# Three buffers for GpSimd's differences, and a later place for ScalarE's convolution copy in a pipelined graph layer

**Profiler page.** One profiled execution on the slowest core, in us unless ns is written; L12 is line 12 of the kernel. 1 busy time (PEld: TensorE's weight loads), 2 busy tenths in 40 slices (PEclk: granted clock), 3 DMA queues, 4 the chain that ended last, 5 costly groups with the idle time before them and its releaser, 6 DMA issues.

```text
span 441.2 us, 18173 instructions; the slowest of 8 cores (431.3 to 441.2 us)
## 1 busy us (share of the span) xinstructions
PE 341.1 (77%) x8045; PEld 196.1 (44%) x8045; DVE 301.5 (68%) x879; ACT 263.4 (60%) x500; POOL 179.8 (41%) x201
## 2 busy tenths in 40 slices
PE   0221069788888889987997967988998879998996
PEld 0221058645445445443595434554454433434443
DVE  5989998447899879996604525787877755646263
ACT  2137163338999889996412465998999982115241
POOL 2065040246766767751003545676776610102000
PEclk9999999989999989998999868998999999999997
DMA  6300123740000000000235995000000000005030
GB/s 124 97 0 3 28 74 58 133 126 4 4 4 4 3 4 3 5 4 1 36 65 161 311 299 188 5 4 4 4 4 4 29 1 1 0 1 192 1 97 6
DMA packets 15438, 23.11 MB, mean 52 GB/s; under 512 B 4128, under 2 KB 7680, under 8 KB 15360
## 3 DMA queue, kind: packets, MB, share of 16 engines
q1 hardware_dynamic: 13552, 20.60, 16.9%
q10 hardware_dynamic: 1808, 1.35, 1.5%
HBM read 19.77 MB, written 0.08 MB: 45 GB/s over the span
## 4 chain that ended last, share of the span: by engine, by line
PE 44%; DVE 23%; ACT 11%; issue 10%; POOL 8%; DMA 2%; SPq 0%; DVEq 0%; ACTq 0%; POOLq 0%
PE weighed_ps L891 5%; PE conv_ps L981 5%; POOL work L488 4%; PE conv_ps L880 4%; PE scores_ps L928 4%; PE conv_ps L991 4%; PE turned_ps L940 4%; PE weighed_ps L1074 3%; PE weighed_ps L965 3%; ACT work L697 3%; ACT work L661 3%; POOL work L506 2%; DVE rr_own L1526 2%; DVE work L1545 2%; DVE w_qkv L1320 2%
## 5 line engine op out<-in xcount | busy, mean ns | idle before, releaser
L488 POOL TENSOR_TENSOR work<-work 128x480 f16<-128x480 f32 (+1 forms) x88 | 89.8, 1041 | 60.7 <-DVE work L1454 57.6
L697 ACT ACTIVATE work<-weighed_ps 64x480 f32<-64x480 f32 (+1 forms) x176 | 98.3, 558 | 19.2 <-PE weighed_ps L965 17.9
L506 POOL TENSOR_TENSOR work<-work 128x512 f16<-128x512 f32 (+1 forms) x44 | 51.2, 1164 | 83.3 <-ACT work L661 83.3
L981 PE MATMUL conv_ps<-work,w_nb 128*128 128x480 f32 (+1 forms) x88 | 49.4, 646 | 12.8 <-ACT work L715 12.3
L647 ACT ACTIVATE work<-turned_ps 128x1024 f16<-128x1024 f16 (+1 forms) x44 | 44.6, 1014 | 18.3 <-PE turned_ps L940 17.2
L1516 DVE TENSOR_REDUCE mx<-scores_ps 128x16 f32<-128x192 f32 (+1 forms) x44 | 15.5, 353 | 55.2 <-PE scores_ps L928 55.1
L991 PE MATMUL conv_ps<-work,w_nb 128*128 128x480 f32 (+1 forms) x88 | 48.2, 630 | 0.0
L928 PE MATMUL scores_ps<-work 64*32 64x12 f16 x2816 | 34.6, 166 | 12.3 <-issue 12.3
L965 PEld LDWEIGHTS weighed_ps<-work 30*128 30x128 f16 x2784 | 26.4, 94 | 30.7 <-issue 30.6
L928 PEld LDWEIGHTS scores_ps<-work 64*32 64x32 f16 x2816 | 24.9, 91 | 26.7 <-issue 19.4
L467 POOL TENSOR_SCALAR w_qkv<-work,kcol 128x896 bf16<-128x896 f32 (+2 forms) x8 | 19.7, 2477 | 39.6 <-DVE kcol L1308 22.3
(11 more groups left out here) (273 smaller groups left out, 578.5 us busy)
## 6 DMA issues: line engine op xcount, KB each, us to landing
w_qkv<-w_q SPq DMA_DIRECT2D x2, 2048.0 KB, 19.6
marks_area<-w_o SPq DMA_DIRECT2D x2, 2048.0 KB, 24.0
work<-key_scratch SPq DMA_DIRECT2D x4, 512.0 KB, 5.7
work<-feats SPq DMA_DIRECT2D x32, 64.0 KB, 2.4
w_up_area<-w_a SPq DMA_DIRECT2D x1, 2048.0 KB, 11.2
w_qkv<-w_a SPq DMA_DIRECT2D x1, 2048.0 KB, 9.3
w_qkv<-w_k SPq DMA_DIRECT2D x1, 1024.0 KB, 8.5
w_qkv<-w_v SPq DMA_DIRECT2D x1, 1024.0 KB, 11.9
```

The source lines that it names most:

```text
L488: pool.tensor_tensor(over(G["d"][:, slot, g, 32 * first:], [[32, GROUPS - first], [K, GROUP], [1, K]]), over(G["sorted_t"][:, 0, g, at:], ...
L506: pool.tensor_tensor(G["a_lo"][:, 1 - par, blocks], G["et"][:, 1 - par, blocks], G["a_hi"][:, 1 - par, blocks], ALU.subtract).then_inc(wei ...
L697: ins = act.activation(over(G["u"][rows, par, q, :], [[ROWS, STRIPS], [ROWS * STRIPS, tiles(t)], [1, ROWS]]), over(weighed_ps[rows, 0, c0: ...
L981: pe.matmul(to, w_nb[:, L, 0, :], G["u"][:, par, 0, 0:n * K], start=True, stop=False)
```

**Starting point.**

- median of 3 runs: 438.85 us (437.86 to 439.46)
- profiled execution: 443.02 us, span of the slowest core 441.2 us
- TensorE busy (matmul): 341.1 us, 77% of the span
- VectorE busy: 301.5 us, 68%
- ScalarE busy: 263.4 us, 60%
- GpSimd busy: 179.8 us, 41%
- ScalarE L697 (weighed sums, u_out): 98.3 us in 176 pieces of 558 ns
- ScalarE L715 (conv_out): 23.5 us in 42 pieces of 560 ns
- idle of TensorE before L981, mostly for L715: 12.8 us

**Reference program.**

```python
# per layer; 4 curve orders, k = 10 neighbours in a window around each point
gf = concat([center, neigh - center])              # differences to the neighbours
x16 = allf.reshape(B * N, k, total).astype(float16)
qh = x16.reshape(B * N, k, nheads, 64)
scores = einsum('bihd,bjhd->bhij', qh, qh) / 8
attn = softmax(scores)
out = einsum('bhij,bjhd->bihd', attn, qh)          # weighed sums
fused = out @ W_lin.T + b_lin
h = einsum('oc,bnkc->bonk', W_conv, fused)         # convolution
h = lrelu(instance_norm(h, (2, 3))).max(axis=-1)
```

**Modification.** The difference tile has three slots in place of two. GpSimd calls `differences(0)` and `differences(1)` ahead of the loop, and in each step the low half of the weights first and then `differences(t + 2)`; its wait on `scores_ready` reaches one step further back. TensorE reads slot `t % 3`. In the second layer GpSimd's first differences and VectorE's first points wait for all scores of the layer before. On ScalarE `conv_out` stands first in the step, for block t-4, where it stood between the rounding and the second half of `u_out`, for block t-3. TensorE's order of work is unchanged.

```diff
+SLOTS = 3
-                      ("d", (2, PAIRS, GROUPS * 32), F16), ("e", (2, TILES * HEADS, 32), F32),
+                      ("d", (SLOTS, PAIRS, GROUPS * 32), F16), ("e", (2, TILES * HEADS, 32), F32),
...
-                def differences(t, slot, b):
-                    if base + t >= 2:
-
-                        pool.wait_ge(scores_ready, base + t - 1)
+                def differences(t):
+                    slot = t % SLOTS
+                    if base + t >= SLOTS:
+
+                        pool.wait_ge(scores_ready, base + t - SLOTS + 1 if t else base)
...
                 def step(t, par, b):
-                    if t + 1 < ALL_STEPS:
-                        differences(t + 1, 1 - par, b)
                     if 1 <= t <= ALL_STEPS:
...
                         pool.tensor_tensor(G["a_lo"][:, 1 - par, blocks], G["et"][:, 1 - par, blocks], G["a_hi"][:, 1 - par, blocks],
                                            ALU.subtract).then_inc(weights_low, 1)
-
-                differences(0, 0, None)
+                    if t + 2 < ALL_STEPS:
+                        differences(t + 2)
+
+                differences(0)
+                differences(1)
                 steps(pool, step)
...
                 def step(t, par, b):
+                    if t >= 4:
+                        conv_out(t - 4)
                     if t < ALL_STEPS:
                         turned_out(t)
...
                     if 1 <= t < ALL_STEPS:
                         rounded(t - 1, (t - 1) % 2)
-                    if 3 <= t <= ALL_STEPS + 2:
-                        conv_out(t - 3)
                     if 2 <= t <= ALL_STEPS + 1:
                         u_out(t - 2, t % 2, 1)
...
                 if L:
-                    dve.wait_ge(scores_ready, base - 1)
+                    dve.wait_ge(scores_ready, base)
```

More of the change, by code:

```diff
@@ L206, in program @@
         rr_own = sb("rr_own", [P, 2, TILES * HEADS, GROUP], F32)
-        after_rows = B * PAIRS * (S_WIDTH + NPAD) + PAIRS * GROUPS * 32 + 2 * TILES * HEADS * 32 - B * METHODS * N
+        after_rows = B * PAIRS * (S_WIDTH + NPAD) + SLOTS * PAIRS * GROUPS * 16 + 2 * TILES * HEADS * 32 - B * METHODS * N
         plan_rank = [("rows", (B * METHODS, N), F32), ("for_d_and_e", (after_rows,), F32), ("cblk", (3, SPLIT), F32),
@@ L928, in head_scores @@
                                     ins = pe.matmul(scores_ps[32 * g:32 * g + 32, par, o0:o0 + WINDOW],
-                                                    G["d"][rows, par, q, c0:c0 + 32], G["d"][rows, par, q, c0 + 32 - WINDOW:c0 + 32],
+                                                    G["d"][rows, t % SLOTS, q, c0:c0 + 32], G["d"][rows, t % SLOTS, q, c0 + 32 - WINDOW:c0 + 32],
                                                     start=False, stop=True, tile_position=(HEAD * hh, 32 * g),
@@ L940, in gram @@
                             ins = pe.transpose(turned_ps[:, 0, :].bitcast(F16)[:, o0:o0 + P],
-                                               G["d"][:, par, q, P * tile:P * (tile + 1)], ident16[:])
+                                               G["d"][:, t % SLOTS, q, P * tile:P * (tile + 1)], ident16[:])
                     ins.then_inc(differences_turned, 1)
```

**After the run.** The kernel now needs 10.0% more time.

The changed kernel takes 482.8 us (481.06 to 483.62, 4 runs) against 438.75 us of the kernel before on the same chip: a ratio of 1.100, 95% interval 1.096 to 1.104. It is slower by 44 us, beyond the range that was forecast (453 to 473 us). The cores of one half of the chip now and then run a few per cent slower at a lower clock, whatever the kernel; the medians in this document are of all executions, the ratios leave such ones out.

A forecast was written before the change was run, and what follows sets the result against it. ScalarE was taken to set the pace mid-layer, beside a nearly as long loop that the moved copy lengthens to 5.62 us: 0.66 us in about 18 steps per layer, 24 us in two, GpSimd zero; 463 us, range 453 to 473.

The forecast's parts named there:

- this loop: Middle of each layer: ScalarE's convolution copy, first convolution half, weighing, both halves of the weighed sums, next copy; 5.62 us a step.
- The length of the loop: Steps in the middle of each graph layer: 5.62 us each after the change, against 4.96 us before.
- The 24 us forecast for the loop over both layers: Both layers: 0.66 us added in about 18 steps of each, 24 us if the second goes as the first.
- The GpSimd part: GpSimd's differences and low halves: same program order, only a wait reaching further back, which the third buffer allows; counted zero.
- the long steps: Both layers: one that the new slack doesn't swallow adds a little, one that it swallows takes a little off.

**Why the slowdown was foreseen and its size was not.**

**The main cause: the convolution copy was put behind the second half of the weighed sums, in a loop through the single convolution bank.** With that one move and nothing else of the change the kernel took 482.28 us, 1.0958 (1.0901 to 1.1016) of the kernel before; the whole change takes 482.8 us. With the copy put back and the rest kept it took 439.88 us, 1.0013 (0.9987 to 1.0039). The forecast (463 us, range 453 to 473) named this loop, and it holds: TensorE's first convolution half waits for ScalarE's copy out of the bank, weighing stands behind that matmul, both halves of the weighed sums and the rounding stand behind weighing on ScalarE, and the next copy now stands behind all of them.

**The length of the loop was right.** The forecast added 0.71 + 1.18 + 0.68 + 0.08 us from the copy's start to the weighed sums, and 1.16 + 0.65 + 1.16 us to the next copy: 5.62 us. The changed kernel's timeline has 5.64 us in three steps of four, with the copy at 134.19, the convolution half at 134.90, weighing at 136.08, the sums at 136.84 and 138.66, the next copy at 139.83. The idle time of TensorE until that copy rose from 12.8 to about 59 us over the kernel. The 24 us forecast for the loop over both layers (0.66 us in each of about 36 steps, over a mean of 4.96 us before) hold as well: with the gap filled so that the clock stays up, the two stretches from the second to the last copy of a layer take 218.7 us, against 193.9 us in the kernel before (113.23 to 210.95 and 271.34 to 367.50), 24.8 us more (25.9 on the mean of the eight cores). This is a net figure, as the kernel before has a few long steps of its own in these stretches, of 5.8 to 6.7 us on the slowest core; most of them are no longer seen in the longer loop with the gap filled.

**That the loop is what costs, and not the lateness of the copy, is shown** by weighing ahead of the first convolution half with the copy left late: 445.34 us, 1.0098 (1.0056 to 1.0141), with most steps 4.6 to 4.9 us long. What weighing first gives with the copy in its old place was not run, so how much of the last 1% belongs to the late copy is not known.

**The GpSimd part was right.** The forecast gave zero to the third buffer and to the low half placed first, since the order of GpSimd's work stays the same; the kernel with that part alone measured 1.0013 (0.9987 to 1.0039) of the kernel before.

**The step that failed: the forecast took every step at 5.62 us, gave the long steps only "a little" in either direction, and set no term for TensorE's clock.** The new idle time made the clock fall more often. On the slowest core every fourth step lasts about 7.0 us and not 5.64 us, in both layers; the slowest core of the kernel before has one such step in each layer (6.26 and 6.24 us, granted clock 0.73). In one such step of the changed kernel the granted clock averages 0.76, and 0.50 from 127.9 to 131.2 us, against 1.00 in the steps on both sides; the two convolution matmuls take 1.94 us in it and 1.04 us outside it; and what TensorE did before it was wait 1.56 us for the copy. 1.94 against 1.04 us is near the two to one of the chip's full and lower clock, 2.4 and 1.2 GHz. The loop runs through TensorE's matmuls: from the copy's start to the first half of the weighed sums it is 4.02 us in the slow step (127.18 to 131.20) and 2.65 us in the next (134.19 to 136.84), which is all of the 1.37 us by which the step is longer.

Four matmuls put into the wait, 1.04 us of work that nothing needs, removed every long step and took 10.7 us off the two stretches; the kernel then took 476.23 us, 1.0804 (1.0760 to 1.0848).

The Trainium skill, in "TensorE: Matmul & The Clock Gate", Part 1, says that the lower clock is the default state and that activity releases it. The trace agrees, since added activity alone kept the clock at 1.00 through the steps; over the first layer's stretch it was 0.94 without the four matmuls and 0.98 with them. The same page, under "HAM oscillation — how this bites in real kernels", describes a matmul loop whose wait in each round drops the clock again and again. This case has that in kind: a wait in each step, and on the slowest core a fall in every fourth.

**The rest of the gap.** The profiled spans differ by 40.1 us (481.3 against 441.2), the medians by 44; the 3.9 us between come from the profiled execution of the kernel before, which took 443.02 us, 4.3 above its median, against 0.35 above it in the changed kernel. Of the 40.1, the two stretches give 35.5: 24.8 of the loop with the gap filled and 10.7 of the clock. The other 4.6 lie ahead of the second copy of the first layer (+2.7), between the layers up to the second copy of the next (+2.7) and behind it (-0.8). The first steps of each layer lie in the first two, and the forecast left them out; how far the loop or the clock acts there wasn't measured.

**What to carry to other kernels.**

Before moving an operation in an engine's order, write down the loop that runs through the buffer it frees: what waits for it on the other engine, what stands behind that waiter in program order, and which operations of the first engine wait for those. An operation moved by one place can take its neighbour (here 1.16 us) into that loop, and each step then gets longer though no engine has more work. Where a change opens an idle gap on TensorE inside the loop, add a term for its clock (here 10.7 us beside 24.8 of the loop); and if the waiting matmul can't start earlier, put work that does not need the buffer (here the weighing) ahead of it.

**What the runs showed of the hardware that was not expected.**

TensorE's clock fell inside a loop in which the engine waited 1.4 to 1.6 us in each step of 5.64 us. On the slowest core of the changed kernel it fell at regular distances: copies at 127.18, 151.10, 175.02 and 198.92 us begin the long steps, 23.9 us apart, each with 1.37 us more. On other cores, and with the copy moved alone, the distances vary, and so does the length of the long steps (5.8 to 7.0 us). With the wait filled down to 0.70 us a step, the clock was 1.00 from 116.5 to 212.5 us and from 291.8 to 388.0 us.

The stretch between the layers took 3.6 us more with the four added matmuls a step (66.7 against 63.1 us), which gave back a third of the 10.7 us, though the growth lies ahead of the first added matmul of the second layer. The granted clock explains little of it: over the whole stretch it was no lower (0.90 against 0.86). TensorE paused there for nothing that the profile shows, up to 3.7 us at a time, while the DMA engines were 97 to 98% busy for 16 to 17 us of it; whether the two belong together wasn't tried.

TensorE's wait of 1.4 to 1.6 us a step is for the copy out of the single convolution bank. The Trainium skill, in "PSUM — Partial Sum Buffer", section "PSUM bank collisions raise a hardware error", says that TensorE's writes and another engine's reads in one bank and quadrant must be kept apart by semaphores, so that the wait can't just be left out; no run here shows it.
